# A transformer block on one core: causal masks of the wide score tiles added by VectorE instead of by TensorE

## The diff under test

In the steps of query blocks 7, 6, 5 and 4 (steps 1, 3, 5 and 7), where the masked columns lie wholly in the second bank, TensorE writes the second bank first and VectorE adds the mask to it in place, ahead of the row maxima. The other four steps keep their mask matmuls, which now stand right before the scores. Copies of transposed groups are dealt out anew: of the groups of a wide step ScalarE has 0, 1 and 3 and VectorE has 2; of a narrow step ScalarE has the even and VectorE the odd ones, as before. The projections `v1` and `k0` change places. In steps with a product with the values, transposes of groups 2 and 3 now stand ahead of it, and the copies and evictions of ScalarE are in another order behind the exponentials.

```diff
-    JOBS = {1: "v0", 2: "v1", 3: "k0", 4: "k1", 5: "q0", 6: "q1"}
+    JOBS = {1: "v0", 2: "k0", 3: "v1", 4: "k1", 5: "q0", 6: "q1"}
...
-    def mask_pieces(c):
-
-        lo, hi = at_step[c] * P + WINDOW, width[c]
-        cuts = [lo] + [b for b in (BANK,) if lo < b < hi] + [hi]
-        return [(a // BANK, a % BANK, a - lo, b - a) for a, b in zip(cuts, cuts[1:])]
+
+
+    hidden_keys = [(q * P + WINDOW, w) for q, w in zip(at_step, width)]
+    EARLY = [lo >= BANK for lo, _ in hidden_keys]
...
-        scored = T("scored", by_head)
+
+        scored = T("scored", [f"{c}{e}" for c in range(STEPS) for e in ("mAB" if EARLY[c] else "AB")])
+        masked = T("masked", [c for c in range(STEPS) if EARLY[c]])
...
-        taken = [T("taken_scalar", [(c, g) for c in range(STEPS) for g in range(0, groups[c], 2)]),
-                 T("taken_vector", [(c, g) for c in range(STEPS) for g in range(1, groups[c], 2)])]
+
+        all_groups = [(c, g) for c in range(STEPS) for g in range(groups[c])]
+
+        def taker(c, g):
+            return int(g == 2) if c % 2 else g % 2
+
+        taken = [T(f"taken_{name}", [cg for cg in all_groups if taker(*cg) == e]) for e, name in enumerate(("scalar", "vector"))]
...
@@ -470,16 +476,23 @@
 
                 ti, tc = back(i, c, T_LAG)
                 turning = carry or c >= T_LAG
-                if turning:
-                    take(tc, 0, ti)
+                mine = [g for g in range(groups[tc]) if turning and taker(tc, g) == 0]
+                for g in mine:
+                    if g < 2:
+                        take(tc, g, ti)
                 exps(c, i)
-                if turning and groups[tc] > 2:
-                    take(tc, 2, ti)
                 if c in ATTEND_AT and (carry or c >= PV_LAG):
+                    for g in mine:
+                        if g >= 2:
+                            take(tc, g, ti)
                     attention_out(ATTEND_AT[c], i if c >= PV_LAG else i - 1)
                 job = JOBS.get(c, "none")
                 if job[0] in "kq" and runs(job, carry, more):
                     queries_keys(job, job_turn(job, i), 1 - r if job_turn(job, 0) else r)
+                if c not in ATTEND_AT or not (carry or c >= PV_LAG):
+                    for g in mine:
+                        if g >= 2:
+                            take(tc, g, ti)
 
             for c in range(STEPS):
                 step(c, 0, 0, carry=False)
...
@@ -593,10 +606,18 @@
 
             def row_max(c, i):
 
+                lo, hi = hidden_keys[c]
+                rows = banks[:, SCORE[0]:SCORE[0] + 4, :].rearrange("p (h b) n -> p h (b n)", h=2)
+                if EARLY[c]:
+
+                    dve.wait_ge(scored.sem, scored.after(f"{c}m", i))
+                    for h in range(2):
+                        last = nc.vector.tensor_tensor(rows[:, h, lo:hi], rows[:, h, lo:hi], mask[:, 0:hi - lo], ALU.add)
+                    last.then_inc(masked.sem, 1)
+                    dve.wait_ge(masked.sem, masked.after(c, i))
                 for h in range(2):
                     dve.wait_ge(scored.sem, scored.after(f"{c}{HEADS[h]}", i))
-                    src = banks[:, SCORE[h]:SCORE[h] + 2, :].rearrange("p b n -> p (b n)")[:, 0:width[c]]
-                    nc.vector.tensor_reduce(negmax[:, c, h:h + 1], src, AX.X, ALU.max, negate=True).then_inc(maxed.sem, 1)
+                    nc.vector.tensor_reduce(negmax[:, c, h:h + 1], rows[:, h, 0:hi], AX.X, ALU.max, negate=True).then_inc(maxed.sem, 1)
 
             def invert(c, i):
...
@@ -646,13 +667,12 @@
                 ti, tc = back(i, c, T_LAG)
                 turning = carry or c >= T_LAG
                 row_max(c, i)
-                if turning and groups[tc] > 1:
-                    take(tc, 1, ti)
+                for g in range(groups[tc]):
+                    if turning and taker(tc, g) == 1:
+                        take(tc, g, ti)
                 job = JOBS.get(c, "none")
                 if job[0] == "v":
                     evict(job, i, r, carry, more)
-                if turning and groups[tc] > 3:
-                    take(tc, 3, ti)
                 invert(c, i)
                 if c in OUTPUTS:
                     evict(OUTPUTS[c], i, r, carry, more)
...
@@ -803,40 +823,44 @@
                     last = mm(banks[:, ATTEND, (2 + b) * P:(3 + b) * P], attn[:, j, b * P:(b + 1) * P], w, start=True, stop=True)
                 last.then_inc(wo_done.sem, 1)
 
-            def masks(c, i):
-
-                pe.wait_ge(exped.sem, exped.after(*(lambda t, s: (f"{s}B", t))(*back(i, c, 1))))
-                for h in range(2):
-                    for b, col, m0, w in mask_pieces(c):
-                        mm(banks[:, SCORE[h] + b, col:col + w], ident16[:], mask16[:, m0:m0 + w], start=True, stop=False, skip_group_check=True)
-
             def score(c, i, r):
 
-                masked = {b for b, _, _, _ in mask_pieces(c)}
+                n, s = back(i, c, 1)
+                pe.wait_ge(exped.sem, exped.after(f"{s}B", n))
                 if c < 2:
                     pe.wait_ge(qk_done.sem, qk_done.after(("q0", "q1")[c], i))
                 edges = list(range(0, width[c], BANK)) + [width[c]]
-                for b, (a, z) in enumerate(zip(edges, edges[1:])):
+                parts = list(enumerate(zip(edges, edges[1:])))
+                covered = set()
+                if not EARLY[c]:
+
+                    lo, hi = hidden_keys[c]
+                    cuts = [lo] + [e for e in (BANK,) if lo < e < hi] + [hi]
+                    covered = {a // BANK for a in cuts[:-1]}
+                    for h in range(2):
+                        for a, z in zip(cuts, cuts[1:]):
+                            mm(banks[:, SCORE[h] + a // BANK, a % BANK:a % BANK + z - a], ident16[:], mask[:, a - lo:z - lo],
+                               start=True, stop=False, skip_group_check=True)
+                for k, (b, (a, z)) in enumerate(reversed(parts)):
                     terms = ((0, 0), (0, 1), (1, 0))
                     for n, (sq, sk) in enumerate(terms):
                         for h in range(2):
                             last = mm(banks[:, SCORE[h] + b, 0:z - a], qt[r][sq][half(h), at_step[c] * P:(at_step[c] + 1) * P], kt[r][sk][half(h), a:z],
-                                      start=n == 0 and b not in masked, stop=n == 2, skip_group_check=True)
-                            if z == width[c] and n == 2:
+                                      start=n == 0 and b not in covered, stop=n == 2, skip_group_check=True)
+                            if n == 2 and k == len(parts) - 1:
                                 last.then_inc(scored.sem, 1)
+                    if EARLY[c] and k == 0:
+                        last.then_inc(scored.sem, 1)
 
             def turn(c, g, i):
 
                 pe.wait_ge(normed.sem, normed.after(f"{c}B", i))
-                if g >= 2:
-                    pe.wait_ge(taken[g % 2].sem, taken[g % 2].after((c, g - 2), i))
-                else:
-
-                    n, s = back(i, c, 1)
-                    if groups[s] <= g % 2:
-                        n, s = back(i, c, 2)
-                    k = max(k for k in range(groups[s]) if k % 2 == g % 2)
-                    pe.wait_ge(taken[g % 2].sem, taken[g % 2].after((s, k), n))
+
+                n, s, k = i, c, g - 2
+                while k < 0:
+                    n, s = back(n, s, 1)
+                    k = max((k for k in range(groups[s]) if k % 2 == g % 2), default=-1)
+                pe.wait_ge(taken[taker(s, k)].sem, taken[taker(s, k)].after((s, k), n))
                 for t in range(4 * g, min(4 * g + 4, 2 * blocks[c])):
                     kb, h = t // 2, t % 2
                     last = nc.tensor.transpose(banks[:, TRANSPOSED[g % 2], (t - 4 * g) * P:(t - 4 * g + 1) * P],
...
@@ -877,24 +901,23 @@
                 job = JOBS.get(c, "none")
                 if c in JOBS and runs(job, carry, more):
                     k = JOB_ORDER.index(job)
-                    name, t = (JOB_ORDER[k - 1], i) if k else (JOB_ORDER[-1], i - 1)
+                    earlier = [name for name in JOB_ORDER[:k] if runs(name, carry, more)]
+                    name, t = (earlier[-1], i) if earlier else (JOB_ORDER[-1], i - 1)
                     misc_read(name, job_turn(name, t))
                     if not carry and k == 0:
                         done(pe, pa.h, "h", CHUNKS - 1)
                     project(job, job_turn(job, i), 1 - r if job_turn(job, 0) else r)
+                if turning and attending:
+                    turns_of(tc, ti, (2, 3))
                 if attending:
                     attend(ATTEND_AT[c], *((i, r) if c >= PV_LAG else (i - 1, 1 - r)))
                 if c in OUTPUTS and runs(OUTPUTS[c], carry, more):
                     output(OUTPUTS[c], job_turn(OUTPUTS[c], i))
-                if turning:
+                if turning and not attending:
                     turns_of(tc, ti, (2, 3))
```

(49 more changed lines are left out.)

## The computation

```python
q, k, v = split(h @ Wg.T + bg)                       # (4, 16, 1024, 64)
dots = einsum('bhid,bhjd->bhij', q, k) * 64 ** -0.5
mask = arange(n)[None, :] >= arange(n)[:, None] + 64 # a query sees keys up to 63 ahead of it
attn = softmax(where(mask, -inf, dots), axis=-1)
out = einsum('bhij,bhjd->bhid', attn, v)
```

## Baseline

| | before |
|---|---|
| median of three runs | 1378.57 us |
| the profiled execution | 1380.04 us, span 1378.1 us |
| PE, matmuls | 1340.4 us busy, 97% |
| DVE | 869.2 us, 63% |
| ACT | 828.0 us, 60% |
| POOL | 1041.0 us, 76% |
| granted TensorE clock, mean | 0.997 |

### One profiled run, no edit

How to read it: one execution, slowest core, us unless ns; L and a number is a source line. 1 busy time by engine, 2 the same in 40 slices (tenths; PEclk the granted TensorE clock), 3 DMA queues, 4 the chain that set the end, 5 groups by cost and what they waited for, 6 DMA issues and landing times.

```text
span 1378.1 us, 33797 instructions
## 1 busy us (share of the span) xinstructions
PE 1340.4 (97%) x11538; PEld 1028.8 (75%) x11538; DVE 869.2 (63%) x1726; ACT 828.0 (60%) x1790; POOL 1041.0 (76%) x656
## 2 busy tenths in 40 slices
PE   5989999999999999999999999999999999999988
PEld 4756777777777777777777777777777777777777
DVE  5855666666666666666566666666666666666655
ACT  2445666666666666666666666666666666666642
POOL 6838777787777877777777778777787777787883
PEclk9999999999999999999999999999999999999999
DMA  3100000000000000000000000000000000000001
GB/s 114 43 0 22 22 22 21 21 21 21 21 3 18 21 21 21 21 21 21 21 21 21 0 21 21 21 21 21 21 21 21 21 15 6 21 21 0 1 10 53
DMA packets 31359, 29.47 MB, mean 21 GB/s; under 512 B 7009, under 2 KB 26338, under 8 KB 31330
## 3 DMA queue, kind: packets, MB, share of 16 engines
q1 hardware_dynamic: 31330, 29.09, 6.9%
HBM read 8.07 MB, written 2.10 MB: 7 GB/s over the span
## 4 chain that ended last, share of the span: by engine, by line
PE 94%; DVE 2%; ACT 2%; DMA 1%; issue 1%; SPq 0%; ACTq 0%; POOL 0%; DVEq 0%; POOLq 0%
PE banks L842 24%; PE banks L859 23%; PE banks L823 20%; PE banks L745 8%; PE banks L803 4%; PE banks L749 4%; PE banks L723 3%; PE banks L811 3%; PE banks L715 2%; PE banks L716 2%; DVE kt L556 1%; DMA xres<-in_x 1%; ACT kt L388 1%; ACT probs L452 1%; PE banks L703 1%
## 5 line engine op out<-in xcount | busy, mean ns | idle before, releaser
L372 POOL TENSOR_SCALAR probs<-probs,recips 128x320 f32<-128x320 f32 (+7 forms) x512 | 946.7, 1863 | 273.4 <-DVE recips L604 272.2
L599 DVE TENSOR_REDUCE negmax<-banks 128x1 f32<-128x320 f32 (+7 forms) x512 | 392.7, 808 | 159.6 <-PE banks L823 159.6
L460 ACT ACTIVATE probst<-banks 128x512 f32<-128x512 f32 (+1 forms) x416 | 241.7, 581 | 367.5 <-PE banks L842 363.7
L452 ACT ACTIVATE probs<-banks,negmax 128x320 f32<-128x320 f32 (+7 forms) x512 | 399.1, 784 | 17.8 <-DVE negmax L599 9.3
L842 PE MATMUL banks<-ident,probs 128*128 128x128 f32 x2752 | 390.5, 280 | 3.0 <-DVE probst L611 2.0
L842 PEld LDWEIGHTS banks<-ident,probs 128*128 128x128 f32 x2752 | 298.3, 141 | 66.4 <-issue 52.6
L859 PE MATMUL banks<-probst,vs 128*64 128x128 f32 (+1 forms) x3712 | 326.5, 327 | 0.1
L859 PEld LDWEIGHTS banks<-probst,vs 128*64 128x64 f32 x3712 | 231.2, 137 | 120.6 <-issue 52.5
L823 PE MATMUL banks<-kt,qt 64*128 64x512 f32 (+4 forms) x2496 | 297.8, 364 | 0.0
L611 DVE COPY probst<-banks 128x512 f32<-128x512 f32 x320 | 202.2, 632 | 101.4 <-PE banks L842 101.2
L823 PEld LDWEIGHTS banks<-kt,qt 64*128 64x128 f32 x2496 | 205.0, 185 | 46.9
(11 more groups left out here) (60 smaller groups left out, 776.3 us busy)
## 6 DMA issues: line engine op xcount, KB each, us to landing
hslot<-h_sb SPq DMA_DIRECT2D x32, 512.0 KB, 3.2
wslot<-in_wqkvt SPq DMA_DIRECT2D x32, 128.0 KB, 2.9
wslot<-wq_sb SPq DMA_DIRECT2D x32, 64.0 KB, 2.5
y<-xres SPq DMA_DIRECT2D x8, 256.0 KB, 2.3
xres<-in_x SPq DMA_DIRECT2D x2, 256.0 KB, 3.7
wo_sb<-in_wot SPq DMA_DIRECT2D x1, 512.0 KB
wq_sb<-in_wqkvt SPq DMA_DIRECT2D x1, 512.0 KB
bslot<-bqk_sb SPq DMA_DIRECT2D x32, 1.0 KB, 1.8
```

The lines of the kernel that those rows point to most:

```text
L372: nc.gpsimd.tensor_scalar(here, here, recips[:, c, h:h + 1], None, ALU.mult).then_inc(normed.sem, 1)
L452: nc.scalar.activation(probs[c, h][:, 0:width[c]], src, ACT.Exp, bias=negmax[:, c, h:h + 1], accum_out=sums[:, c, h:h + 1]).then_inc(exped ...
L460: nc.scalar.activation(probst[c // 2 % 2][:, 4 * g:4 * g + w, c % 2 * P:(c % 2 + 1) * P], banks[:, TRANSPOSED[g % 2], 0:w * P].rearrange(" ...
L599: nc.vector.tensor_reduce(negmax[:, c, h:h + 1], src, AX.X, ALU.max, negate=True).then_inc(maxed.sem, 1)
```

## Forecast, written ahead of the run

TensorE, busy for 97% of the span, was taken to bound the attention loop. A loss of 0.3 us a turn, 10 us in 32 turns, plus step 7's stall made 12 us; it predicted 1389 us, range 1366 to 1402 us.

## On the chip

Run time went up by 0.52%.

The kernel takes 1385.66 us after the change, the median of five runs (1384.56 to 1387.09), against 1378.57 us before (1377.15 to 1380.2, five runs). The ratio is 1.0052, its 95% interval 1.0037 to 1.0067: it is slower by 7.1 us. The profiled execution took 1385.66 us, with a span of 1383.8 us and a mean granted TensorE clock of 0.997, as before.

What follows compares the result with a forecast made beforehand.

Steps and rivals of the forecast that it cites:

- sum of +12 us: Attention loop: +0.3 us a turn, 10 us in 32 turns, plus VectorE's stall in step 7, makes 12 us slower.
- a mask pair costs 0.21 us: TensorE, start of mask pair to scores: 0.21 us, 0.16 at 64 columns; four pairs give 0.79 us a turn, 25 in all.
- one more copy delays the exponentials by about 0.5 us: ScalarE, even steps: group 1's copy makes next scores 0.35 us later in step 0, 0.16 in step 2; step 6 even.
- step 4 has 0.8 us of room: Step 4: 0.8 us of room for ScalarE's extra copy, so the masks' 0.2 us is a gain.
- the adds are hidden: VectorE's eight adds mostly run while TensorE writes the other bank; only step 7 stalls, no more than 0.1 us a turn.
- three evictions fewer on VectorE: VectorE loses three evictions a turn, one reason given for counting nothing for its adds except in step 7.
- The other side: Exponentials have room except in step 0, or ScalarE's copies come earlier: about 1358 us; faster by over 0.2% had 0.28.
- sum of steps: Even steps: 0.35 us later in step 0, 0.16 in step 2, 0.2 gained in step 4; up to 0.1 in step 7.

## Review

### Why the prediction was right, and where it was off

The prediction was 1389 us with 62% for slower, and the time is 1385.7 us. Its cause held; three of its terms were off. Its own sum of +12 us (its terms, 0.41 us a turn, make 13) leads to about 1390.6 us, and it gives no reason for the 1389. Measured were +7.1 us. In what follows the length of a step is the time from the start of its scores to the start of the next step's scores, a mean over the steady turns.

The main cause of the slower time is the copies, not the masks. After the change ScalarE copies two groups of transposed probabilities, not one, ahead of the exponentials of steps 0, 2, 4 and 6, and the scores of the next step must wait for those exponentials, since the score banks exist once. In step 0 the exponentials came 0.48 us later against the copies and TensorE stood idle for 0.43 us. With VectorE's adds left out in both, the kernel takes 1360.5 us with the old dealing of the copies and 1384.9 us with the new: the dealing costs 24.3 us, or 25.4 us with each time taken against runs of the kernel before made beside it.

Against it stand the savings. With the old dealing and no adds the kernel is 19.2 us faster than the one before. With the projections `v1` and `k0` put back in their old steps, and nothing else, the changed kernel took 6.2 us more. The other 13 us or so are put down to the mask matmuls by subtraction; this takes the parts as additive, which no run tests. It also lumps in what else the change moves: transposes ahead of the products with the values, which touch steps 1, 3, 5 and 7, where no length differs by more than 0.05 us between those two kernels, and the second bank written first in every step with two banks. The step lengths agree roughly: steps 0, 2 and 6 are 0.06, 0.15 and 0.02 us shorter than before and step 4 is 0.39 us shorter, 0.25 of it by the projections. That leaves 0.37 us a turn, 12 us, for the masks.

Point by point:

- That a mask pair costs 0.21 us between its start and that of the scores (0.16 us with 64 columns), 0.79 us a turn for four, 25 us in all. As gross gain this was too large: about 13 us is what the subtraction above leaves. With the masks back on TensorE after the change, the kernel was 22.5 us slower, but only since three of the four pairs then stood right behind a wait. Where TensorE ran on without one, a pair was worth 0.11 us (step 4, 3.84 against 3.95 us). The timelines of step 6 show why. Before, mask and scores start 0.88 and 1.08 us after the start of the last transposes:

```profile
618.48 1.22 PE L823 MATMUL banks<-kt,qt 64*128 64x512 f32 x12
619.63 1.09 PE L842 MATMUL banks<-ident,probs 128*128 128x128 f32 x8
...
621.86 1.04 PE L842 MATMUL banks<-ident,probs 128*128 128x128 f32 x8
622.74 0.28 PE L811 MATMUL banks<-mask,ident 128*128 128x128 bf16 x2
622.94 1.27 PE L823 MATMUL banks<-kt,qt 64*128 64x512 f32 x12
```

  With the odd copies given back to VectorE the scores start 0.97 us after it, not 0.88:

```profile
613.17 1.30 PE L848 MATMUL banks<-kt,qt 64*128 64x64 f32 x12
614.40 1.09 PE L866 MATMUL banks<-ident,probs 128*128 128x128 f32 x8
...
616.64 1.04 PE L866 MATMUL banks<-ident,probs 128*128 128x128 f32 x8
617.61 0.58 PE L848 MATMUL banks<-kt,qt 64*128 64x192 f32 x6
```

  Yet step 6 was only 0.02 us shorter than before in that kernel (4.46 to 4.44). The first rows show where the rest went: its own scores take 1.23 us to the next transposes (613.17 to 614.40) where they took 1.15 (618.48 to 619.63). They begin with the bank of 64 columns now; no run puts that order back alone.

- That one more copy delays the exponentials by about 0.5 us, so that step 0, with 0.05 us of room, ends 0.35 us later, step 2, with 0.18 us, 0.16 us later, and step 6 comes out even. Measured: 0.39, 0.14 and 0.04 us. This was right, and it carried the direction. Profile and skill agree on the size: the Trainium skill, Vector Engine (DVE) Microarchitecture Reference, "Measured stream behaviour on trn2", gives ScalarE 0.833 ns a column and about 98 ns an instruction, which makes an estimate of 0.52 us for 512 columns; here, in the kernel before, the first exponential of step 0 started 0.49 us after the start of the copy ahead of it (629.13 to 629.62).
- That step 4 has 0.8 us of room and gains the 0.2 us of its masks. It gained 0.39 us. The step missed that the swap of `v1` and `k0` changes the path: before, `k1` in step 4 had to wait for VectorE's remainder of `k0`. With the swap alone undone the kernel took 1391.8 us, 6.2 us more, and step 4 grew by 0.25 us. That leaves 0.13 us or so for the mask pair.
- That the adds are hidden, but for a stall of up to 0.1 us a turn in step 7. Step 7 is as long with them as without, 5.00 us. Without the adds the kernel took 1384.9 us, 0.8 us less, and what there is shows in step 3 (0.02 us). But this holds only because of the very copies that cost the time. With the odd copies back at VectorE, step 7 was 0.38 us longer and the adds cost 10.7 us. The prediction counted three evictions fewer on VectorE as no more than relief; they are what keeps the adds off the path, worth some 10 us against the 24.3. So this term came out near nothing partly by luck.
- The other side, with most of the 25 us kept and 1358 us, did not come. No kernel that computes all of the masks came near it; the two that give copies back to VectorE took 1371.2 and 1369.7 us.

Against its sum of steps (0.35 + 0.16 - 0.2 + 0.1, 0.41 us a turn) 0.21 us came: step 4 gained 0.19 us more than forecast, and step 7 lost 0.02 us and not 0.1. Both errors made the forecast too slow; they did not cancel each other, and small differences in the other steps took back only a little.

So the trade in one line: dealing the copies anew cost some 24 us on ScalarE and kept some 10 us of adds off the path. The net is 14.5 us, which giving the odd copies back to VectorE measured directly, and with them back the kernel with this change is 0.6% faster than before.

### What to carry to other kernels

Where one buffer is freed at the end of a chain over three engines, read the room in front of the engine that waits for it, step by step, before moving work to an engine that is "only 60% busy": the place in its queue decides, not the share. A 0.5 us copy on ScalarE ahead of the exponentials cost up to 0.45 us a step, while the same kind of copy behind them (group 3) cost nothing that the step lengths show: with only group 1 given back to VectorE, steps 0, 4 and 6 were as long, within 0.01 us, as with all odd groups given back. The Trainium skill, Perfetto Trace Analysis, "Optimizing Scalar/DVE Operations", speaks of engines that "aren't saturated, but are causing bubbles on other engines", and advises breaking up their instructions. The trace agrees with the case, ScalarE 62% busy with two bubbles a turn on TensorE; the advice no run here tries. And a change that bundles several edits is read best as a ledger of step lengths, for its parts can each be larger than the sum: about 25 us for the copies, 1 for the adds and -19 for the rest make 7. That this sum closes proves nothing, since each part is the difference of two neighbouring kernels between before and after; the step lengths, 0.21 us a turn or 7 us in 32 turns, are the independent count.

### What the runs showed of the hardware that was not expected

- A matmul's cost read from one start to the next is not what its removal gives. In step 4 the bf16 mask pair took 0.20 us from its start to the scores, and the step was only 0.11 us shorter without it: scores right behind a group of eight fp32 transposes started 0.97 us after the start of the group, where masks started 0.88 us after it.
- TensorE resumed soon after the work it waited for, and not always equally soon. In step 2, after 0.23 us of idle time, the scores started 0.05 us after the end of the last sum of the exponentials (604.13 to 604.18); in step 0, after 0.43 us, they started 0.13 us after it (632.13 to 632.26). The scores behind step 0 wait for a second semaphore in the code, that of the projected queries, of which VectorE had ended the last part at 625.38; that this second wait makes the difference is not shown.
- VectorE's in-place add of a bf16 mask to the fp32 scores in their bank took 0.29 us in the median (0.22 us at the least, with the form of 64 columns among them). In step 1 it ran while TensorE wrote the other bank (adds at 633.26, scores from 632.26 to 633.91), and the step was as long with the adds as without, 6.26 us.
